# Who makes the fp32r rests in the first expert group: VectorE alone, or VectorE with GpSimd

### Which function is being tuned?

```python
h = conv1d(x, weight, groups=4, padding=4) + (cond_128 @ c_weight.T)[:, :, None] + bias[None, :, None]
ratio = mean(abs(h[:, 19:, :])) / (mean(abs(h[:, :19, :])) + 1e-8)          # per sample
scores = softmax(concat([h, ratio]) @ gate_w + gate_b)
top_val, top_idx = top_k(scores, 2); top_val /= sum(top_val) + 1e-8
pre = einsum('bsd,edf->ebsf', h, w1) + b1
act = stack([tanh(pre[0]), gelu(pre[1]), silu(pre[2])])
expert = einsum('ebsf,efd->ebsd', act, w2) + b2
out = x + sum(top_val[..., i] * expert[top_idx[:, 0, i]] for i in range(2))   # experts taken from channel 0
```

### What does the change do?

GpSimd's loop of rests in the first group is taken out, and so are VectorE's waits for it. VectorE makes the weight rests of units 3, 5, 7, 9, 11 and 13 and the eight activation rests itself, at the same places of its stream as in the later groups. The weight rests of units 0 and 1, ahead of the group, stay on GpSimd.

```diff
--- before.py
+++ after.py
@@ -181,7 +181,6 @@
         GATE_BANK = CONV_GROUPS
         H_STEPS = {9: (0, 2), 10: (2, 4), 11: (4, 6)}
         H_STEPS_0 = {13: (0, 2), 14: (2, 4), 15: (4, 6)}
-        POOL_UNITS = range(1, 14, 2)
         CONV_COPIES = (3, 5, 7, 9)
         H_QUADS = (QUADS - 2, QUADS - 1, QUADS)
         FIRST_COPIES, SECOND_COPIES = (4, 6, 8, 10, 12, 13, 14), (0, 2, 4, 6, 7)
@@ -386,11 +385,6 @@
                     pool.wait_ge(w_lo_done, u)
                 pool.tensor_tensor(w_lo[:, u % RING, :], w_raw[:, u % RING, :], w_hi[:, u % RING, :].bitcast(f32), ALU.subtract).then_inc(w_lo_done, 1)
 
-            def split_act(m):
-
-                pool.wait_ge(act_hi_done, m + 1)
-                pool.tensor_tensor(act_lo[:, m, :], act_f[:, m % 2, :], act_hi[:, m, :].bitcast(f32), ALU.subtract).then_inc(act_lo_done, 1)
-
             def group(g, first=False):
                 e = pool.value_load(table[0:1, ds(g + NSLOT, 1)], min_val=0, max_val=E - 1)
                 if past(g, 1):
@@ -398,11 +392,6 @@
                     pool.wait_ge(act_done, g * KC)
                 pool.tensor_copy(now[:, :], traits[:, ds(e, 1), :].rearrange("p e k -> p (e k)")).then_inc(traits_now, 1)
                 if first:
-                    for u in range(11):
-                        if u + 3 in POOL_UNITS:
-                            split_w(u + 3)
-                        if 1 <= u <= KC:
-                            split_act(u - 1)
                     pool.wait_ge(routed, 3)
                 if past(g, 1):
                     pool.wait_ge(acc_done, 2 * tiles_before(g))
@@ -857,8 +846,6 @@
                         dve.wait_ge(two_done, g * KC + m + 1)
                         if past(g, 1) or m >= 2:
                             dve.wait_ge(act_hi_done, g * KC + m - 1)
-                            if first:
-                                dve.wait_ge(act_lo_done, m - 1)
                         step_a = dve.scalar_tensor_tensor(out=mix[:, par, 0, 0:n], in0=zz[:, par, 0:n], scalar=now[:, 0:1], in1=th[:, par, 0:n],
                                                           op0=ALU.add, op1=ALU.mult)
                         step_a.then_inc(mixed, 1)
@@ -868,11 +855,9 @@
                         dve.wait_ge(funcs_done, g * KC + m + 1)
                         dve.scalar_tensor_tensor(out=act_f[:, par, 0:n], in0=ge[:, par, 0:n], scalar=now[:, 1:2], in1=mix[:, par, 1, 0:n],
                                                  op0=ALU.mult, op1=ALU.add).then_inc(act_done, 1)
-                    if first and u + 2 in POOL_UNITS:
-                        dve.wait_ge(w_lo_done, u + 3)
-                    if not (last and u + 3 >= UNITS or first and u + 3 in POOL_UNITS):
+                    if not (last and u + 3 >= UNITS):
                         split_w(g * UNITS + u + 3, (u + 3) % 4)
-                    if 0 <= m < KC and not first:
+                    if 0 <= m < KC:
                         dve.wait_ge(act_hi_done, g * KC + m + 1)
                         dve.tensor_tensor(act_lo[:, m, 0:n], act_f[:, par, 0:n], act_hi[:, m, 0:n].bitcast(f32), ALU.subtract).then_inc(act_lo_done, 1)
 
```

### What did one profiled run look like?

The page is one execution under the profiler, slowest core; times in us unless marked ns, Lnnn a source line. Parts: engine busy times, 40 slices in busy tenths (PEclk is TensorE's granted clock), DMA queues, the critical chain, the costliest instruction groups (busy, mean ns, idle before and its releaser), DMA issues.

```text
span 1658.8 us, 27445 instructions
## 1 busy us (share of the span) xinstructions
PE 1627.4 (98%) x8320; PEld 1444.8 (87%) x8320; DVE 1225.4 (74%) x1673; ACT 983.8 (59%) x1487; POOL 179.1 (11%) x129
## 2 busy tenths in 40 slices
PE   7999899999999999999999999999999999999998
PEld 5777879889899898898998988989989899898887
DVE  6897688677686686776867768668677686686886
ACT  5767537557465475564755746647557466475664
POOL 6567420000000000000000000000000000000000
PEclk9999899999999999999999999999999999999999
DMA  7975888557576575665755746657557566575875
GB/s 252 374 286 212 312 313 265 174 193 211 182 214 190 179 235 164 203 199 183 215 178 188 236 161 211 196 181 229 166 195 214 183 204 196 182 216 171 268 234 165
DMA packets 110936, 353.82 MB, mean 213 GB/s; under 512 B 14672, under 2 KB 14896, under 8 KB 110640
## 3 DMA queue, kind: packets, MB, share of 16 engines
q1 hardware_dynamic: 109856, 352.47, 65.8%
q10 hardware_dynamic: 1040, 0.88, 0.2%
HBM read 298.67 MB, written 71.40 MB: 223 GB/s over the span
## 4 chain that ended last, share of the span: by engine, by line
PE 88%; DVE 6%; DMA 2%; ACT 1%; issue 1%; SPq 1%; POOL 1%; ACTq 0%; DVEq 0%
PE bank L1035 43%; PE bank L1023 41%; PE bank L932 2%; DVE ht L598 1%; DVE hg_lo_odd L604 1%; DMA w_raw<-in_w_dram 1%; DVE w_lo L604 1%; DMA h_park<-ht 1%; POOL x_lo L352 1%; PE bank L948 1%; DVE mix L862 0%; DVE w_lo L829 0%; DVE mix L866 0%; PE bank L937 0%; SPq L195 0%
## 5 line engine op out<-in xcount | busy, mean ns | idle before, releaser
L485 ACT ACTIVATE w_hi<-w_raw 128x1024 fp32r<-128x1024 f32 x368 | 390.6, 1062 | 397.5 <-PE bank L1035 368.7
L829 DVE TENSOR_TENSOR w_lo<-w_raw,w_hi 128x1024 fp32r<-128x1024 f32 x360 | 439.0, 1221 | 198.2 <-ACT w_hi L485 197.7
L1023 PE MATMUL bank<-h_hi,w_hi 128*128 128x384 f32 (+1 forms) x1472 | 484.3, 329 | 4.3 <-ACT ge L527 3.2
L1023 PE MATMUL bank<-h_lo,w_hi 128*128 128x384 f32 (+1 forms) x1472 | 483.5, 328 | 0.0
L1023 PE MATMUL bank<-h_hi,w_lo 128*128 128x384 f32 (+1 forms) x1472 | 483.5, 328 | 0.0
L1035 PE MATMUL bank<-w_hi,act_hi 128*128 128x512 f32 x1056 | 418.2, 396 | 0.5 <-DVE w_lo L829 0.5
L1035 PE MATMUL bank<-w_hi,act_lo 128*128 128x512 f32 x1056 | 417.8, 396 | 0.0
L1035 PE MATMUL bank<-w_lo,act_hi 128*128 128x512 f32 x1056 | 417.8, 396 | 0.0
L1023 PEld LDWEIGHTS bank<-h_hi,w_hi 128*128 128x128 f32 x1472 | 278.4, 189 | 6.3 <-issue 4.0
L1023 PEld LDWEIGHTS bank<-h_lo,w_hi 128*128 128x128 f32 x1472 | 278.4, 189 | 1.0
L1023 PEld LDWEIGHTS bank<-h_hi,w_lo 128*128 128x128 f32 x1472 | 278.3, 189 | 0.0
(11 more groups left out here) (180 smaller groups left out, 1210.7 us busy)
## 6 DMA issues: line engine op xcount, KB each, us to landing
w_raw<-in_w_dram SPq DMA_DIRECT2D x368, 512.0 KB, 4.0
h_raw<-h_park SPq DMA_DIRECT2D x132, 256.0 KB, 2.9
out_dram<-acc SPq DMA_DIRECT2D x128, 256.0 KB, 2.9
acc<-out_dram SPq DMA_DIRECT2D x126, 256.0 KB, 3.6
x_raw<-in_xs_dram SPq DMA_DIRECT2D x32, 516.0 KB, 8.8
h_park<-ht SPq DMA_DIRECT2D x16, 1024.0 KB, 6.1
h_park<-zeros SPq DMA_DIRECT2D x6, 256.0 KB, 7.6
out_dram<-zeros SPq DMA_DIRECT2D x6, 256.0 KB, 8.1
```

The source lines that it names most:

```text
L485: act.activation(w_hi[:, r, :], w_raw[:, r, :], ACT.Copy).then_inc(w_hi_done, 1)
L829: dve.tensor_tensor(w_lo[:, r, :], w_raw[:, r, :], w_hi[:, r, :].bitcast(f32), ALU.subtract).then_inc(w_lo_done, 1)
L1023: last = pe.matmul(bank[L1_BANK + u % 2][:, 0:size(g) * C], a[:, w, k * P:(k + 1) * P], b[:, 0:size(g), k * C:(k + 1) * C], start=(k + i = ...
```

### How long did it take before?

| | |
|---|---|
| time, median of 3 | 1661.71 us (1661.33 to 1663.18) |
| profiled execution: time, span | 1660.52 us, 1658.8 us |
| busy over the span: PE, DVE, ACT, POOL | 98%, 74%, 59%, 11% |
| first expert group on TensorE | 156.70 to 244.31 us of the span |
| mean granted TensorE clock over the span | 0.994 |
| GpSimd weight rests from 150 to 245 us | 8 instructions, mean 2519 ns |
| GpSimd activation rests from 150 to 245 us | 8 instructions, mean 1267 ns |

### Faster or slower?

Change in run time: -0.28%.

Ten runs each: 1657.12 us after (1656.11 to 1658.99) against 1662.03 us before (1660.19 to 1664.14). The ratio is 0.9972, 95% interval 0.9962 to 0.9981: 0.28%, or 4.6 us, faster (the two medians lie 4.9 us apart).

What follows compares the result with a forecast made beforehand. VectorE's routing chain was taken to bound the first group: +7.0 - 7.7 - 4.0 = -4.7 us, start some 0.4 us earlier, 0.4 us taken back for clock and DMA. Forecast 1657.4 us, range 1655.4 to 1659.8.

Steps and rivals of the forecast that it cites:

- TensorE is not its own bound in this group: First expert group: TensorE twice waits for VectorE's routing, 3.0 us for the pair choice, 2.7 us for the row indices.
- VectorE's added work on the path: VectorE, 178.77 us to the row indices: three weight rests at 1.22 us, six activation rests at 0.55 us, +7.0 us.
- Stretches that vanish: VectorE, 178.77 to 215.31 us: instructions lengthened whenever GpSimd runs a rest return to normal, about -7.7 us.
- Waits of VectorE that vanish: VectorE, 178.77 to 215.31 us: its waits, mostly echoes of slow rests, go too, -4.0 us.
- The sum for that chain: VectorE's path to the row indices: added work, vanished stretches and vanished waits, +7.0 - 7.7 - 4.0 = -4.7 us.
- a start that is 0.3 us earlier in the group: Start of VectorE's chain: hangs on DMA issued behind the last logits, claimed some 0.4 us earlier.
- The price of the longer wait: TensorE after the row indices: lower granted clock after the longer wait, and saturated DMA, take back 0.4 us.
- TensorE's wait for the row indices: First group: with no wait for the pair choice, TensorE reaches the row indices early and waits nearly 5 us.
- That the end is set by the row indices and nothing later takes the gain back: Chain's gain becomes the end's, about 4.5 to 5 us; later waits have more than 4 us of slack.
- The strongest other side: Long VectorE records not GpSimd's doing: added work merely lengthens the chain, end about 1666 us; chance of slower 0.06.

### Why was the prediction right?

The main cause: in the first expert group VectorE's stream sets when the routing results come, TensorE waits for them, and GpSimd's rests, which read SBUF, made VectorE's instructions beside them stand still, the worst for nearly the whole rest (a 2-element copy took 2.37 us instead of 0.17 us beside a weight rest of 2.39 us). On the way to the row indices VectorE lost 8.4 us so, and it loses none of it when it makes the rests itself, at 1.22 us for a weight rest. Shown by: idle GpSimd subtractions added to the kernel after, with nobody waiting, took it from 1657.1 to 1666.6 us; GpSimd fills, about as long, with VectorE waiting for them, left it at 1657.8 us.

The Trainium skill says the same of instructions with two inputs: in "SBUF — State Buffer", section "Who interferes with whom", a VectorE instruction with two SBUF inputs contends with a GpSimd instruction that reads SBUF, not with one that only writes it, by an exclusive lock in which the order of issue decides who blocks. The traces agree: an activation rest on VectorE took 2.25 us instead of 0.55 us beside a reading instruction, 0.55 us beside a fill. The 2-element copy has one input, and that rule does not cover it; the last section comes back to such instructions.

The steps, one by one:

- TensorE is not its own bound in this group, but waits for routing on VectorE. Right: the 3.0 us wait for the pair choice vanished and the row indices came 5.8 us earlier in the group.
- VectorE's added work on the path, +7.0 us by three weight rests and six activation rests. A little too much: the next instruction starts 1.13 to 1.14 us after a weight rest began and, where it waits for nothing else, 0.47 us after an activation rest (records of 1.22 and 0.55 us overlap their followers), so it was about 3 x 1.13 + 6 x 0.47 = 6.2 us. With the two items below, 6.2 - 8.4 - 3.4 = -5.6 us.
- Stretches that vanish, -7.7 us. Measured by the same instructions in both traces: the two mix steps 1.1 and 1.4 us, the 2-element copy 2.2, a 64x1 tensor_tensor of the pair choice 2.2, three smaller ones 1.6; together 8.4 us before rounding. Put down to the rests that ran beside them, 5.4 us stood beside GpSimd's weight rests and 3.0 us beside its activation rests.
- Waits of VectorE that vanish, -4.0 us, taken mostly for echoes of GpSimd's slow rests. The size was nearly right (0.6 us of waiting was left after, so -3.4 us), the reason was not: these three waits end with an output of ScalarE, which ScalarE makes only after VectorE's own activation before. VectorE's timeline before, an activation and the next mix:

```profile
197.77 0.62 DVE L869 SCALAR_TENSOR_TENSOR act_f<-ge,now,mix 128x384 f32<-128x384 f32 x1
200.10 0.62 DVE L862 SCALAR_TENSOR_TENSOR mix<-zz,now,th 128x384 f32<-128x384 f32 x1 [1.71 <-ACT th L526]
```

after:

```profile
194.92 0.62 DVE L856 SCALAR_TENSOR_TENSOR act_f<-ge,now,mix 128x384 f32<-128x384 f32 x1
195.45 1.22 DVE L818 TENSOR_TENSOR w_lo<-w_raw,w_hi 128x1024 fp32r<-128x1024 f32 x1
196.59 0.55 DVE L862 TENSOR_TENSOR act_lo<-act_f,act_hi 128x384 fp32r<-128x384 f32 x1
197.25 0.62 DVE L849 SCALAR_TENSOR_TENSOR mix<-zz,now,th 128x384 f32<-128x384 f32 x1
```

From the end of the activation to the mix it is 1.71 us here in both kernels. Before, VectorE stood still in that time; after, it makes a weight rest and an activation rest in it. So the waits did not go because GpSimd's rests went, but because VectorE's added work fills them. That VectorE waited for GpSimd's results cost nothing either: with GpSimd's fills and VectorE waiting for them the time stayed at 1657.8 us.

- The sum for that chain, forecast at -4.7 us, was measured from 178.77 to 215.31 us before and from 179.81 to 210.88 us after: 36.54 against 31.07 us, -5.5 us. With a start that is 0.3 us earlier in the group (0.4 was forecast), the row indices come 5.8 us earlier, counted from the group's first matmul.
- The price of the longer wait was the mis-sized term: 0.4 us was taken off for clock and DMA, and 1.4 us was lost. The matmuls behind the wait, kernel before (start, length of the run of matmuls):

```profile
215.36 0.94 PE bank L1006 x6
216.30 14.34 PE bank L1035 x54
```

after:

```profile
210.93 1.68 PE bank L991 x6
212.62 15.00 PE bank L1020 x54
```

The same 60 matmuls took 1.68 + 15.00 against 0.94 + 14.34 us, 1.4 us more, with TensorE busy throughout. TensorE in windows, kernel after (window, length, busy, granted clock, DMA share, GB/s):

```profile
211.00:214.00 3.00, 3.00 (x10) 0.50 1.17 492
214.00:216.00 2.00, 2.00 (x6) 0.50 0.33 137
216.00:219.00 3.00, 3.00 (x11) 0.76 0.57 197
219.00:222.00 3.00, 3.00 (x14) 1.00 0.88 236
```

and before:

```profile
214.00:216.00 2.00, 0.64 (x5) 1.00 0.37 152
216.00:219.00 3.00, 3.00 (x10) 0.58 0.15 59
219.00:222.00 3.00, 3.00 (x12) 0.85 0.27 96
```

After 3.2 us of standing still the clock is at 0.50, the 1.2 GHz level, from 211 to 216 us, and back at 1.00 from 219 us. Before, after 2.7 us, it is still at 1.00, the 2.4 GHz level, while the first matmuls run, from 215.36 us on, then 0.58 and 0.85 up to 222 us. So the clock fell in both kernels, but later and for less time before. That leaves 5.8 - 1.4 = 4.4 us for the end of the group: 87.66 to 83.26 us. The forecast had 5.1 us of earlier row indices less 0.4 us; the larger gain and the larger price nearly cancelled, so that the time came out at 1657.1 us against 1657.4 us is in part luck.

- TensorE's wait for the row indices was forecast at nearly 5 us and was 3.2 us. 0.7 us of the difference is the row indices' larger gain (5.8 us instead of 4.7 + 0.4). The rest means that TensorE arrived 6.3 us earlier and not 7.4 us, as the forecast implies. Of the 6.3 us, 3.8 us were won up to the end of the pair choice's matmuls, and 2.5 us behind them by the clock, which the forecast did not name: before, TensorE came out of the 3.0 us wait at 0.50, and without that wait it stayed at 1.00. Before, then after:

```profile
197.00:200.00 3.00, 3.00 (x11) 0.50 1.04 246
...
193.00:197.00 4.00, 4.00 (x25) 1.00 0.86 293
```

Arriving earlier only lengthens TensorE's wait for the row indices; it does not move the end.
- That the end is set by the row indices and nothing later takes the gain back: right, the mixing weights and the next hidden states brought no wait of TensorE in the kernel after.
- The strongest other side, 1666 us if the long VectorE records were not GpSimd's doing, was refuted: the kernel took 1657.1 us, and GpSimd's idle subtractions alone brought such records back.

Which half of the change matters: moving the weight rests alone gave 1656.5 us, the whole gain; moving the activation rests alone gave 1662.7 us, none. The rows fit: for a weight rest VectorE lost more beside GpSimd (5.4 us) than its own three cost (3 x 1.13 = 3.4 us), for the activation rests about as much (3.0 against 6 x 0.47 = 2.8 us). In the traces the weight-only kernel's first group is 85.12 us against 83.26 us of the full change, so the activation rests may be worth something there; the times do not show it, and it stays open.

### What carries over to other kernels?

Where VectorE's stream is on the path, work handed to GpSimd that reads SBUF is no help unless it takes less of VectorE's time than doing it there: here up to 2.2 us of standing still, according to what VectorE had to do at that moment, against 1.22 us of work for a weight rest. Count as free what VectorE can do while it would wait anyway. Look for it as tiny VectorE instructions with absurd durations (a 2-element copy of 2.37 us) whose end lies within some hundredths of a us of the end of a GpSimd instruction (209.43 and 209.41 us). And an earlier release after a longer stand of TensorE can pay part of the gain to the granted clock: here 1.4 of 5.8 us.

### What did the runs show of the hardware?

In these records whoever comes second waits, GpSimd too. Two activation rests of GpSimd in the kernel before:

```profile
182.62 1.37 POOL L392 TENSOR_TENSOR act_lo<-act_f,act_hi 128x384 fp32r<-128x384 f32 x1 [1.71 <-ACT act_hi L532]
...
199.02 1.01 POOL L392 TENSOR_TENSOR act_lo<-act_f,act_hi 128x384 fp32r<-128x384 f32 x1 [3.23 <-ACT act_hi L532]
```

The first began 0.72 us into a VectorE weight rest (181.90 to 183.12 us) and took 1.37 us, the second beside no such rest 1.01 us. Two more, at 190.91 and 202.61 us, began 0.72 us into a VectorE weight rest as well and took 1.36 and 1.37 us.

Unexpected was that a GpSimd fill, which reads nothing, held a VectorE tensor_scalar of 16 columns to the fill's end (1.16 us against 0.23 us). The Trainium skill, in "SBUF — State Buffer", section "Who interferes with whom", names tensor_scalar and copies among the operations that can take the shared port pair in a 2-port mode and then contend with GpSimd. This record fits it, and so does the 2-element copy of 2.37 us beside a weight rest, but no run here shows in which mode these instructions ran.
